# Scaling the first four token tiles one by one behind their projection

### What is the reference?

```python
def _layernorm(x, axis=-1, eps=1e-5):
    m = jnp.mean(x, axis=axis, keepdims=True)
    v = jnp.var(x, axis=axis, keepdims=True)
    return (x - m) / jnp.sqrt(v + eps)
...
    def _L0_attn_ref(x, W_DQ, W_UQ, W_DKV, W_UKV, W_QR, W_KR, W_O, q_norm_w, k_norm_w):
...
        xh = x.reshape(b, t, H, HD).transpose(0, 2, 1, 3)
        c_q = jnp.einsum('bhtd,ld->bhtl', xh, W_DQ)
        q_c = jnp.einsum('bhtl,dl->bhtd', c_q, W_UQ)
        q_c_norm = _rms_norm(q_c, q_norm_w)
        q_r = jnp.einsum('bhtd,rd->bhtr', q_c_norm, W_QR)
        q = jnp.concatenate([q_c_norm, q_r], axis=-1)
        c_kv = jnp.einsum('bhtd,ld->bhtl', xh, W_DKV)
        kv = jnp.einsum('bhtl,dl->bhtd', c_kv, W_UKV)
        k_c, v_c = (kv[..., :HD], kv[..., HD:])
        k_c_norm = _rms_norm(k_c, k_norm_w)
        k_r = jnp.einsum('bhtd,rd->bhtr', xh, W_KR)
        k = jnp.concatenate([k_c_norm, k_r], axis=-1)
        scores = jnp.einsum('bhqd,bhkd->bhqk', q, k) * scale
...
        attn = jax.nn.softmax(scores + causal, axis=-1)
        ctx = jnp.einsum('bhqk,bhkd->bhqd', attn, v_c)
        out = jnp.einsum('bhtd,od->bhto', ctx, W_O)
...
    x = x + _L0_attn_ref(_layernorm(x, axis=-1), ...)
    x = x + _L0_ffn_ref(_layernorm(x, axis=-1), ...)
```

### What was edited?

For the first window alone, the list of steps gets a "scale" after each tile's projection, in which ScalarE makes that tile's RMS scales, GpSimd scales the tile and the DMA queue transposes it; the later windows keep their place. All four tiles are loaded at the beginning, the third and fourth into `xl2`, a buffer of the feed-forward part that is free then. The squares of the first four tiles go to two halves of `x2T`, also free then, instead of the single `sq`, so ScalarE waits for the sum before the last one. The counts of the semaphores follow.

```diff
@@ -136,6 +136,8 @@
                     yield "first", first, hc
                 if hc % 2 == 1 and w + 1 < NW:
                     yield "project", (w + 1) * 4 + hc // 8, hc // 2 % 4
+                if hc % 8 == 7 and w < 0:
+                    yield "scale", hc // 8, 0
             if w > 0:
...
@@ -177,7 +179,7 @@
 def scaled_at(g, k):
 
     w, s = divmod(g, 32)
-    if 0 <= s - BURST - 1 - k < 4 and w + 1 < NW:
+    if 0 <= s - BURST - 1 - k < 4 and 0 < w + 1 < NW:
         yield (w + 1) * 4 + s - BURST - 1 - k
...
                 return d_wc[r], 16 * (c // RING + 1)
             return d_ws[r], 16 * (c // RING - (15 - r) // RING)
+
+        def sq_half(nt, r):
+
+            if nt < 4:
+                return x2T[:, r // 2 * 1024:(r // 2 + 1) * 1024]
+            return sq[:]
+
+        def x_tile(n):
+
+            if n in (2, 3):
+                return xl2[n - 2], d_x0[n - 2], 16
+            return xln[n % 2], d_x[n % 2], 16 * (n // 2 + 1 - (1 if n > 3 else 0))
+
+        def scales_of(wn, tc):
+
+            return tc + 1 if wn == 0 else wn + 4
...
                 w, tc = divmod(n, 4)
                 b, qb = divmod(w, NB)
                 t0 = qb * 512 + tc * 128
-                g.dma_start(out=xln[n % 2][:], in_=x_in[b, t0:t0 + 128, :]
-                            ).then_inc(d_x[n % 2], 16)
+                dst, there, _ = x_tile(n)
+                g.dma_start(out=dst[:], in_=x_in[b, t0:t0 + 128, :]).then_inc(there, 16)
...
                             ).then_inc(d_x2[n % 3], 16)
 
             def normalise(n):
-                g.wait_ge(d_x[n % 2], 16 * (n // 2 + 1))
+                src, there, count = x_tile(n)
+                g.wait_ge(there, count)
                 g.wait_ge(ac_rstd, n + 1)
                 if n >= 4:
 
                     g.wait_ge(d_xk[n % 4], 16 * (n // 4))
-                g.tensor_scalar(out=xh[n % 4][:], in0=xln[n % 2][:], scalar1=mv[n % 2][:, 0:1],
+                g.tensor_scalar(out=xh[n % 4][:], in0=src[:], scalar1=mv[n % 2][:, 0:1],
                                 scalar2=rstd[n % 2][:], op0=ALU.subtract, op1=ALU.mult
                                 ).then_inc(po_xh, 1)
...
@@ -506,9 +526,28 @@
                             in_=src.rearrange("(c p) e -> p c e", p=128)
                             ).then_inc(d_wc[c % RING], 16)
 
-            load_x(0)
-            load_x(1)
+            def scale(nt):
+                wn, tc = divmod(nt, 4)
+                g.wait_ge(ac_rs, scales_of(wn, tc))
+                if nt >= 2:
+                    g.wait_ge(d_xq[nt % 2], 16 * (nt // 2))
+
+                g.wait_ge(d_xt[tc], 16 * (wn + 1))
+                xh_h = xh[nt % 4][:].rearrange("p (h f) -> p h f", f=HD)
+                rs_h = rs[:, tc * 32:(tc + 1) * 32].rearrange("p (h k) -> p h k", k=2)
+                g.tensor_tensor(out=xq[nt % 2][:].rearrange("p (h f) -> p h f", f=HD),
+                                in0=xh_h, in1=rs_h[:, :, 0:1].to_broadcast([128, H, HD]),
+                                op=ALU.mult).then_inc(po_xq, 1)
+                g.wait_ge(po_xq, nt + 1)
+                g.tensor_tensor(out=xh_h, in0=xh_h,
+                                in1=rs_h[:, :, 1:2].to_broadcast([128, H, HD]),
+                                op=ALU.mult).then_inc(po_xk, 1)
+
+            for n in range(4):
+                load_x(n)
             for kind, gs, k in schedule():
+                if kind == "scale":
+                    scale(gs)
...
@@ -523,27 +562,13 @@
                     load_xp(n - 1)
                 for nt in tile_at(gs, 1):
                     normalise(nt)
-                    if nt + 2 < NT:
+                    if 2 <= nt and nt + 2 < NT:
                         g.wait_ge(po_xh, nt + 1)
                         load_x(nt + 2)
...
                 for nt in scaled_at(gs, 0):
...
+                    scale(nt)
...
 
+            def scaled_transposes(nt):
+                wn, tc = divmod(nt, 4)
+                sy.wait_ge(po_xq, nt + 1)
+                if wn >= 2:
+
+                    sy.wait_ge(ac_ex, units_before(32 * (wn - 1)))
+                sy.dma_start_transpose(out=tile_of(qT[wn % 2], tc), in_=xq[nt % 2][:]
+                                       ).then_inc(d_xq[nt % 2], 16)
+                sy.wait_ge(po_xk, nt + 1)
+                if wn > 0:
+                    sy.wait_ge(ac_k3, 4 * wn)
+                sy.dma_start_transpose(out=tile_of(xkT, tc), in_=xh[nt % 4][:]
+                                       ).then_inc(d_xk[tc], 16)
+
...
                 if kind == "project" and k == 3:
                     store_values(gs)
+                if kind == "scale":
+                    scaled_transposes(gs)
...
                             sy.wait_ge(d_x2[i], 16 * ((done - 1 - i) // 3 + 1))
+
                     if j >= 2:
                         sy.wait_ge(po_x2h, j - 1)
+                    else:
+                        sy.wait_ge(po_xh, 4)
...
                 for nt in scaled_at(gs, 1):
...
+                    scaled_transposes(nt)
...
         def dve_program(v):
             def ln_stats(n):
-                v.wait_ge(d_x[n % 2], 16 * (n // 2 + 1))
+                src, there, count = x_tile(n)
+                v.wait_ge(there, count)
                 if n >= 2:
                     v.wait_ge(dv_bn, n - 1)
                 for half in range(2):
                     i = v.bn_stats(out=bst[n % 2][:, half * 6:half * 6 + 6],
-                                   in_=xln[n % 2][:, half * 512:(half + 1) * 512])
+                                   in_=src[:, half * 512:(half + 1) * 512])
                 i.then_inc(dv_bs, 1)
                 v.wait_ge(dv_bs, n + 1)
                 if n >= 2:
...
                     v.wait_ge(ac_vt, 4 * a + k + 1)
                     if a % 4 == 0 and k == 1 and a > 0:
-                        v.wait_ge(ac_lnr, a // 4)
+                        v.wait_ge(ac_lnr, scales_of(a // 4 - 1, 3))
                     c0 = a % 4 * 32 + k // 2 * 16
+                    half = sq_half(a, k)
                     v.tensor_reduce(out=ms[:, c0:c0 + 16],
-                                    in_=sq[:].rearrange("p (h f) -> p h f", f=HD),
+                                    in_=half.rearrange("p (h f) -> p h f", f=HD),
                                     axis=AX.X, op=ALU.add).then_inc(dv_ms, 1)
                 elif kind == "evict":
                     v.wait_ge(pe_y, 8 * a + 2 * k + 2)
@@ -1179,28 +1214,34 @@
 
             def projected(nt, r):
                 a.wait_ge(pe_pj, 4 * nt + r + 1)
-                if r % 2 == 0 and 2 * nt + r // 2 > 0:
-                    a.wait_ge(dv_ms, 2 * nt + r // 2)
+
+                before = 2 * nt + r // 2 - (1 if nt < 4 else 0)
+                if r % 2 == 0 and before > 0:
+                    a.wait_ge(dv_ms, before)
                 if r == 0 and nt >= 2:
                     a.wait_ge(d_vs[nt % 2], 16 * (nt // 2))
                 src = ps_s[:].rearrange("p (h c) -> p h c", c=512)[:, :, 0:384
                                                   ].rearrange("p h (j e) -> p h j e", e=192)
                 a.activation(
-                    out=sq[:, r % 2 * 512:(r % 2 + 1) * 512].rearrange("p (j h e) -> p h j e", h=2, e=128),
+                    out=sq_half(nt, r)[:, r % 2 * 512:(r % 2 + 1) * 512].rearrange("p (j h e) -> p h j e", h=2, e=128),
                     in_=src[:, :, :, 0:128], func=AF.Square)
                 a.activation(
                     out=vtok[nt % 2][:, r * 256:(r + 1) * 256].rearrange(
                         "p (j h e) -> p h j e", h=2, e=64),
                     in_=src[:, :, :, 128:192], func=AF.Copy).then_inc(ac_vt, 1)
 
-            def rms(wn):
-                a.wait_ge(dv_ms, 8 * wn + 8)
+            def rms(wn, t0, nt):
+
+                c = slice(t0 * 32, (t0 + nt) * 32)
+                n = scales_of(wn, t0 + nt - 1)
+                a.wait_ge(dv_ms, 8 * wn + 2 * (t0 + nt))
                 if wn > 0:
                     a.wait_ge(po_xk, 4 * wn)
-                a.activation(out=lnr[:], in_=ms[:], func=AF.Ln, bias=c_rmseps[:],
+                a.activation(out=lnr[:, c], in_=ms[:, c], func=AF.Ln, bias=c_rmseps[:],
                              scale=1.0 / HD).then_inc(ac_lnr, 1)
-                a.wait_ge(ac_lnr, wn + 1)
-                a.activation(out=rs[:], in_=lnr[:], func=AF.Exp, scale=-0.5).then_inc(ac_rs, 1)
+                a.wait_ge(ac_lnr, n)
+                a.activation(out=rs[:, c], in_=lnr[:, c], func=AF.Exp, scale=-0.5
+                             ).then_inc(ac_rs, 1)
 
             def combined(wn, p0, unit):
                 i = 4 * wn + p0 // 2
@@ -1240,12 +1281,14 @@
                         ln_rstd2(wf * 4 + tc)
                     for nt in scaled_at(b, 0):
                         if nt % 4 == 0:
-                            rms(nt // 4)
+                            rms(nt // 4, 0, 4)
                 elif kind == "keys":
                     combined(b, k, ring)
                     ring += 1
```

(7 more changed lines are left out.)

### What did one profiled run look like?

The page is one execution under the profiler, slowest core; times in us unless marked ns, Lnnn a source line. Parts: engine busy times, 40 slices in busy tenths (PEclk is TensorE's granted clock), DMA queues, the critical chain, the costliest instruction groups (busy, mean ns, idle before and its releaser), DMA issues.

```text
span 4504.0 us, 85634 instructions; the slowest of 8 cores (4479.0 to 4504.0 us)
## 1 busy us (share of the span) xinstructions
PE 3801.3 (84%) x30679; PEld 1943.7 (43%) x30679; DVE 1949.7 (43%) x2466; ACT 2007.0 (45%) x2944; POOL 1134.3 (25%) x750
## 2 busy tenths in 40 slices
PE   2467798899788988899878989899978999989978
PEld 1223444444345443444435444444444545444446
DVE  3351544635325363663325354463432446365410
ACT  2344345454343545455443544545434454544421
POOL 4341232212423232121124232231232323102010
PEclk6578999999899999999989999999989999999999
DMA  4669986565667675566477677656566766644334
GB/s 94 114 145 198 192 193 168 133 167 130 153 173 196 190 161 163 141 142 169 106 187 190 193 170 158 157 138 174 127 155 186 191 174 167 172 122 134 126 116 150
DMA packets 701279, 711.40 MB, mean 158 GB/s; under 512 B 495844, under 2 KB 610564, under 8 KB 668104
## 3 DMA queue, kind: packets, MB, share of 16 engines
q1 hardware_dynamic: 609480, 504.55, 44.0%
q0 software_dynamic: 54528, 117.46, 11.3%
q10 hardware_dynamic: 36864, 83.90, 7.0%
HBM read 504.45 MB, written 117.44 MB: 138 GB/s over the span
## 4 chain that ended last, share of the span: by engine, by line
PE 62%; DVE 9%; DMA 8%; ACT 8%; issue 7%; SPq 3%; POOL 1%; ACTq 1%; DVEq 0%; POOLq 0%
PE ps_f L928 15%; PE ps_f L901 10%; PE ps_t L901 10%; PE ps_s L780 7%; PE ps_t L807 6%; DVE mcol L1074 5%; ACT p_t L1175 4%; PE ps_pv L841 4%; PE ps_t L811 4%; PE ps_l L846 3%; DMA mrow<-mst 2%; DMA x2T<-x2h 1%; PE ps_s L865 1%; DMA xl<-x2s 1%; DVE bst L1028 1%
## 5 line engine op out<-in xcount | busy, mean ns | idle before, releaser
L1074 DVE TENSOR_REDUCE mcol<-ps_s 128x2 f32<-128x1024 f32 (+3 forms) x1280 | 1362.8, 1065 | 1192.0 <-PE ps_s L780 696.4
L1175 ACT ACTIVATE p_t<-ps_t 128x1024 bf16<-128x1024 f32 (+3 forms) x1280 | 1145.9, 895 | 1570.8 <-PE ps_t L811 823.7
L928 PE MATMUL ps_f<-wst,hT 128*128 128x256 bf16 x8192 | 1043.2, 278 | 0.0
L928 PEld LDWEIGHTS ps_f<-wst,hT 128*128 128x128 bf16 x8192 | 760.0, 99 | 284.2 <-issue 164.1
L780 PE MATMUL ps_s<-k_sb,qT 64*128 64x512 bf16 (+3 forms) x2560 | 472.1, 361 | 242.3 <-DVE mcol L1074 209.9
L807 PE MATMUL ps_t<-mrow,aux_w 64*128 64x512 bf16 (+3 forms) x2560 | 472.0, 356 | 197.2 <-DMA mrow<-mst 104.5
L901 PE MATMUL ps_f<-x2T,wst 128*128 128x512 bf16 x2048 | 487.7, 393 | 66.0 <-DMA x2T<-x2h 56.1
L1110 DVE TENSOR_REDUCE ms<-sq 128x16 f32<-128x1024 bf16 x128 | 156.1, 1220 | 894.1 <-ACT vtok L1191 894.1
L811 PE MATMUL ps_t<-qT,k_sb 64*128 64x512 bf16 (+3 forms) x2560 | 475.1, 355 | 0.0
L901 PE MATMUL ps_t<-x2T,wst 128*128 128x512 bf16 x2048 | 463.9, 379 | 12.8 <-ACT hT L1255 12.8
L841 PE MATMUL ps_pv<-p_t,v_sb 128*64 128x512 bf16 (+3 forms) x2560 | 470.0, 369 | 0.0
(11 more groups left out here) (123 smaller groups left out, 2878.4 us busy)
## 6 DMA issues: line engine op xcount, KB each, us to landing
wst<-w_s SPq DMA_DIRECT2D x240, 1024.0 KB, 6.2
xln<-x POOLq DMA_DIRECT2D x64, 512.0 KB, 5.9
xp<-x POOLq DMA_DIRECT2D x128, 256.0 KB, 5.8
x2s<-xp POOLq DMA_DIRECT2D x128, 256.0 KB, 3.6
xl<-x2s SPq DMA_DIRECT2D x64, 512.0 KB, 4.9
xr<-x2s SPq DMA_DIRECT2D x64, 512.0 KB, 8.5
y<-xr SPq DMA_DIRECT2D x64, 512.0 KB, 4.8
v_s<-vtok SPq DMA_DIRECT2D x64, 256.0 KB, 2.8
```

Source lines behind the costliest of these rows:

```text
L928: i = t.matmul(ps_f[:, tc * 256:(tc + 1) * 256], hT[:, kc * 512 + tc * 128:kc * 512 + (tc + 1) * 128], wst[c % RING][:, kc % 16 * 256:(kc ...
L1074: v.tensor_reduce(out=mcol[n % 2][:].rearrange("p (s c) -> p s c", c=4)[:, 2 * qt:2 * qt + 2, k], in_=ps_s[:].rearrange("p (h c) -> p h c" ...
L1175: a.activation(out=p_t[tb_n % 4][:].rearrange("p (h q) -> p h q", q=512)[:, :, q0:512], in_=ps_t[:].rearrange("p (h q) -> p h q", q=512)[: ...
```

### How fast was the old version?

| | |
|---|---|
| time, median of 3 runs | 4513.16 us (4508.88 to 4516.3) |
| profiled execution, its own time | 4505.91 us |
| span of its slowest core | 4504.0 us (all cores: 4479.0 to 4504.0) |
| TensorE busy | 3801.3 us, 84% of the span |
| VectorE, ScalarE, GpSimd busy | 1949.7, 2007.0, 1134.3 us |
| load of one token tile, 512 KB, issue to landing | 5.9 us (median of 64) |
| TensorE busy from 60 to 80 us | 1.01 us of 20 |
| GpSimd busy from 60 to 80 us | 13.23 us of 20 |

### What was predicted before the run?

The prediction took the first 88 us as a serial chain through ScalarE's scales, GpSimd and the last transpose to TensorE's first key matmul. 13.85 + 0.64 + 0.2 = 14.7 us off 4513.2 gave 4498.5 us, range 4489 to 4507 us.

### Did it help?

The changed kernel takes 4495.04 us (median of 7 runs), the kernel before 4513.16 us. The two medians differ by 18 us.

What follows compares the result with a forecast made beforehand.

Steps and rivals of the forecast that it cites:

- Three of four tiles' scaling leaves the path: GpSimd in the serial start: three tiles' scaling falls under the next tile's projection, removing 3 x 4.6 = 13.85 us.
- The room for the squares: ScalarE, first window: a second buffer ends waits inside tiles, but each logarithm waits 2.29 us; about 0 to 0.3 us gained.
- The fourth tile's statistics: Tile 3, counted from 0, in the first window: its statistics waited 0.64 us for its load and gain about that.
- What the start loses leaves the end: First 88 us: nothing else runs beside this chain and everything behind keeps its order, so its loss should leave the end.
- The rival: Loads delay first tile and small weights 5.9 us; next stage's weight copies take back 9; about 4514 us (within 0.2%: 0.16).
- The sum: Whole start: 13.85 from scaling + 0.64 from statistics + 0.2 from squares = 14.7 us off the kernel's time.

### Why was the prediction right?

The main cause: in the kernel before, GpSimd began to scale the first window's four tiles only when all four were projected, and TensorE stood still for those 18.46 us. Scaled tile by tile, three tiles are done while the next is projected (the third is at its last transpose at 61.45 us, before the fourth tile's logarithm at 64.32), and 4.57 us are left behind the last. The first key matmul starts 14.7 us earlier on the mean of the cores (87.8 to 73.1 us), and the time falls by 17 us, with 12 to 22 in its interval.

Point by point:

- *Three of four tiles' scaling leaves the path, 3 x 4.6 = 13.85 us.* Right: the stretch from GpSimd's start to the last transpose fell from 18.46 to 4.57 us, 13.89 us less. With the scaling alone put back behind all four tiles, the stretch was 18.47 us again, the keys started at 85.7 us, and the ratio rose to 0.9982. That the number is this close is partly luck. 4.6 us is an average: in the kernel before the four tiles took 4.46, 5.27, 5.01 and 4.04 us from their first product to their last transpose, the first three longer, while VectorE split a bias beside them. Now the last tile meets the split and takes 4.57 us; an undisturbed one still takes 4.04 us (49.54 to 53.58).
- *The room for the squares gains little on balance, 0 to 0.3 us, because each tile's logarithm waits for the same reduction.* The mechanism was right, the size too small, and it did not follow from its own terms: three tiles of 8.0 to 8.2 us and one of 7.15, against four of 7.82, make 0.1 us gained to 0.5 us lost. A tile took 7.69 to 7.82 us (first squares at 33.80, 41.49, 49.30 and 57.12). The logarithm and the exponential hold up the next square for 0.56 us (40.93 to 41.49), and I had charged up to 1.03, which includes GpSimd's own start behind them. From first square to last logarithm ScalarE took 30.5 us instead of 31.3: 0.8 us gained. The balance of two effects hides what the room is worth: with the squares back in the one buffer and the scaling still tile by tile, the keys come 2.9 us later (76.0 us) and the ratio is 0.9973.
- *The fourth tile's statistics gain the 0.64 us that they waited for a load.* Half of that: the load no longer ends their wait, but the statistics of the tile before do, 0.36 us, so 0.28 us were gained. ScalarE's first square came 0.18 us earlier (33.98 to 33.80).
- *What the start loses leaves the end.* Right, and tested both ways. The keys started at 76.0 us without the room for the squares, at 85.7 with the scaling put back, at 87.8 in the kernel before, and at 89.3 and 104.2 with GpSimd held up ahead of the last tile by 14 and 28 memsets (fillings with zeros of a buffer that nothing reads); the means of the cores were 4484.0, 4493.1, 4496.5, 4498.4 and 4510.8 us. Over the 28 us between the first and the last the end moved by 27 ± 5 us. Delaying the changed kernel's last scaling by 16 us brought the mean of the cores back to that of the kernel before (4498.4 ± 2.8 against 4496.5 ± 1.5 us), so all of the gain, within about 3 us, lies in this one chain.
- *The rival: the four loads hold up the first tile and the small weights by 5.9 us, and the next stage takes back another 9.* Hardly anything of the first half shows. On the mean of the cores TensorE's first instruction, which waits for the last small weight, came at 11.3 us instead of 11.0 (12.61 and 10.98 on the slowest core of each trace, which is not the same core), GpSimd began the first tile's layer norm at 16.4 us instead of 16.5, and the first projection began at 29.8 us instead of 29.6. No run takes the four loads back alone. The second half is out: the mean of the cores fell by 15.7 ± 2.3 us where the keys came 14.7 us earlier.
- *The sum, 14.7 us.* At the first key of the two slowest cores 14.95 us moved (87.97 to 73.02): 13.89 from the scaling, 0.81 from the squares, 0.18 from the earlier first square, 0.12 from the shorter step to GpSimd's start (1.03 to 0.91 us), less 0.05 for the last transpose (3.17 to 3.22 us). The forecast total was met because two mis-sized terms, the statistics too large and the squares too small, nearly cancelled. 4498.5 us was the forecast, and 4495.04 was measured. The rest of the 17 us of the ratio and the 18 us of the medians is not a second effect that any run here supports: 14.7 us is a ratio of 0.9967, inside the interval.

GpSimd's last tile still takes longer than the three before: 2.18 and 2.17 us for its two products, against 1.91 us each for an earlier tile (49.54, 51.60). VectorE splits the bias, 1024 numbers on one partition, at that time. With 14 memsets put ahead of the last tile's scaling, the split was over before GpSimd's products began, and they took 1.92 and 1.91 us; the split's own two-input subtraction took 2.83 us beside the products, 1.21 us beside the memsets and 1.22 us with GpSimd idle (71.52). The Trainium skill, page "SBUF — State Buffer", section "SBUF: two separate sides", says that VectorE and GpSimd share one pair of ports as an exclusive lock, which a VectorE operation takes in a 2-port mode or, when it has two SBUF inputs, only against a GpSimd operation that reads SBUF. The trace agrees for the subtraction and for a reduction: memsets read nothing and slowed the subtraction by nothing that shows, and the single-input reduction at 51.90 us kept its 1.22 us beside a product that kept its 1.91. The split's copy into `b2r` has one input and yet took 2.21 us beside a product, 1.33 us beside the memsets and 0.68 us with GpSimd idle (70.82). Whether it ran in a 2-port mode no run here shows.

### What carries over to other kernels?

Where nothing else is there to hide work behind, at the start above all, a step that collects a whole window before the next engine may begin costs that engine's whole share; cutting the step to the size of a tile leaves only the last tile's, as long as a tile's share (4.0 us here) is shorter than the step it hides under (7.7 to 7.8 us). Price such a change by the tail (here 18.46 us down to 4.57), then look for what the finer cut puts back on the path, here one wait for a reduction per tile, which a second buffer elsewhere paid for. A gain of a third of a per cent is read better from the start of the next stage and from the mean of the cores than from the slowest core alone.

### What I had not expected of the hardware

Making the squares faster by itself ran into the store of the values: with the scaling behind all four tiles, the third tile's first square waited 1.55 us for a store that stood in the DMA queue's order behind the fourth tile's transpose. Of the nearly 5 us forecast, 3.4 were gained between the first square and the logarithm. GpSimd's memset of 128x1024 bf16 with a wait on its own semaphore took 1.15 us each in a row (16.10 us for 14). Operations of VectorE on a single partition lengthened GpSimd's products on 128 partitions: 2.89 us before the change beside the split (70.69), 1.91 us without it (80.76).
